# A graph network kernel: Pool's short writes gathered behind each chunk, and more columns gathered by TensorE

## What was changed

Pool issues all gathers of a chunk one after the other, and only then writes: 800 words per partition, once per chunk in the first layer and three times in the others. TensorE gathers 7.8, 6.4, 7.8 and 4.8 columns of a chunk on average in the four layers, where it was 7.2, 6, 7.2 and 4; Pool gathers so many fewer. The buffers of the one-hot matrices and of the result tiles are set to numbers that divide the new sums of columns: three for four in the third layer, and four one-hot buffers for three in the second.

```diff
-PE_COLS = ((7, 7, 7, 7, 8), (6,) * RING, (7, 7, 7, 7, 8), (4,) * RING)
+PE_COLS = ((8, 8, 8, 7, 8), (7, 6, 6, 6, 7), (8, 8, 8, 7, 8), (5, 5, 5, 4, 5))
 PE_MAX = max(max(c) for c in PE_COLS)
-BIT_BUFS = (3, 3, 4, 4)
-LOOK = (3, 3, 4, 4)
-TILE_BUFS = (3, 2, 4, 2)
-TILE_BANKS = ((4, 5, 7), (4, 5), (2, 3, 4, 5), (4, 5))
+BIT_BUFS = (3, 4, 3, 4)
+LOOK = (3, 4, 3, 4)
+TILE_BUFS = (3, 2, 3, 2)
+TILE_BANKS = ((4, 5, 7), (4, 5), (2, 3, 4), (4, 5))
...
-PAUSE = 32
+PAUSES = (1, 3, 3, 3)
...
-        one_hots = [sb(f"one_hot{b}", [P, H1, P], F32R) for b in range(max(TILE_BUFS))]
+        one_hots = [sb(f"one_hot{b}", [P, H1, P], F32R) for b in range(max(LOOK))]
...
-        pause = mz_m[:, 0:PAUSE]
+        pause = mz_m
...
-        def pauses(l, t, r, j):
-
-            per = [sum(J - c for c in cols) for cols in PE_COLS]
-            return t * per[l] + (TURNS * sum(per[0:l]) + sum(J - c for c in PE_COLS[l][0:r]) + j + START)
+        def pauses(l, t, r, k):
+
+            return t * (RING * PAUSES[l]) + (NCH * sum(PAUSES[0:l]) + r * PAUSES[l] + k + START)
...
                             nc.gpsimd.indirect_dma_start(
                                 out=rows[:, r, j * D:(j + 1) * D], out_offset=None, in_=h_table[:, :],
                                 in_offset=bass.IndirectOffsetOnAxis(ap=idx[:, r, j:j + 1], axis=0)).then_inc(rows_gathered[l % 2][r], 16)
-                            pool.wait_ge(paused, pauses(l, t, r, j))
+                        for k in range(PAUSES[l]):
+                            pool.wait_ge(paused, pauses(l, t, r, k))
                             pool.sem_inc(chunk_begun, 1)
                             nc.gpsimd.memset(pause, 0.0).then_inc(paused, 1)
```

## What the kernel has to compute

```python
edge_index = jnp.stack([src, dst])
h = jnp.maximum(_layernorm(x, axis=-1), 0.0)
x = x + _L0_gnn_ref(h, edge_attr_32, src, dst)        # segment_sum(h[src] * pattern, dst) / deg + h
h = jnp.maximum(_layernorm(x, axis=-1), 0.0)
x = x + _L1_gnn_ref(h, edge_index, L1_gnn_Wq, L1_gnn_Wk, L1_gnn_Wv, L1_gnn_Wo)  # attention by edges
h = jnp.maximum(_layernorm(x, axis=-1), 0.0)
x = x + _L2_gnn_ref(h, L2_gnn_W, src, dst)            # segment_sum(h[src], dst) @ W
h = jnp.maximum(_layernorm(x, axis=-1), 0.0)
x = x + _L3_gnn_ref(h, edge_index, edge_weight1, edge_attr_3, edge_attr_5, L3_gnn_W)
```

## Baseline

| | us |
|---|---|
| median of 3 runs | 13442.49 (13427.43 to 13453.2) |
| the profiled execution, its own time | 13453.29 |
| its span in the trace | 13451.4 |
| busy: TensorE matmul | 11950.2 (89%) |
| busy: Pool | 10955.1 (81%) |
| busy: VectorE | 10048.4 (75%) |
| busy: ScalarE | 3409.0 (25%) |

### One profiled run, no edit

One profiled execution on the slowest core, in us unless ns is written; L12 is line 12 of the kernel. 1 busy time (PEld: TensorE's weight loads), 2 busy tenths in 40 slices (PEclk: granted clock), 3 DMA queues, 4 the chain that ended last, 5 costly groups with the idle time before them and its releaser, 6 DMA issues.

```text
span 13451.4 us, 218928 instructions
## 1 busy us (share of the span) xinstructions
PE 11950.2 (89%) x54963; PEld 9726.4 (72%) x54963; DVE 10048.4 (75%) x13610; ACT 3409.0 (25%) x3808; POOL 10955.1 (81%) x19396
## 2 busy tenths in 40 slices
PE   7999999994799999999589999999679999999995
PEld 6888888883577777777478888888656666666663
DVE  8888888886799999999866666666566666666665
ACT  2222222221233333333232222222211111111110
POOL 6888888887888888888578888888878888888885
PEclk9999999996899999999799999999889999999997
DMA  5455545552444444444354445454333333333331
GB/s 179 149 161 163 159 146 163 163 160 62 115 133 132 133 134 132 133 133 133 82 131 130 135 131 136 132 133 132 100 77 82 82 83 82 84 83 82 82 83 48
DMA packets 1246763, 1612.16 MB, mean 120 GB/s; under 512 B 464660, under 2 KB 1064568, under 8 KB 1245720
## 3 DMA queue, kind: packets, MB, share of 16 engines
q10 hardware_dynamic: 586448, 1044.46, 23.7%
q1 hardware_dynamic: 341512, 397.07, 10.7%
q0 software_dynamic: 318144, 165.10, 8.4%
HBM read 1051.24 MB, written 554.30 MB: 119 GB/s over the span
## 4 chain that ended last, share of the span: by engine, by line
issue 28%; PE 25%; POOL 25%; DVE 18%; ACT 2%; POOLq 1%; DVEq 0%; DMA 0%; ACTq 0%; SPq 0%
POOL rows L449 16%; PE psum L621 12%; PE psum L703 10%; POOL work L454 5%; PE psum L694 3%; DVE tile_rows L836 2%; POOL outs L463 2%; DVE psum L1088 2%; DVE psum L1069 2%; DVE work L1085 2%; DVE rows L843 2%; DVE mx L1077 1%; DVE psum L1055 1%; DVE outs L1099 1%; DVE outs L1091 1%
## 5 line engine op out<-in xcount | busy, mean ns | idle before, releaser
L449 POOL DMA_INDIRECT rows<-h_table,idx x9450 | 9149.6, 968 | 2065.1 <-POOL work L454 1647.3
L621 PE MATMUL psum<-h_parts,one_hot 128*128 128x448 f32 x43036 | 9294.9, 375 | 282.0 <-ACT one_hot L500 201.0
L621 PEld LDWEIGHTS psum<-h_parts,one_hot 128*128 128x128 f32 x43036 | 8154.2, 191 | 1194.5 <-DVE tile_rows L836 215.5
L500 ACT ACTIVATE one_hot<-keys 128x896 fp32r<-128x896 bf16 x2178 | 2001.0, 948 | 5362.4 <-PE psum L621 2621.1
L836 DVE TENSOR_TENSOR tile_rows<-psum,h_mask 128x448 f32<-128x448 f32 x3074 | 1909.0, 621 | 1297.0 <-PE psum L621 1006.9
L843 DVE TENSOR_REDUCE rows<-tile_rows 128x32 f32<-128x448 f32 x3074 | 1895.9, 617 | 74.5
L703 PE MATMUL psum<-work,bd_t 128*128 128x512 f32 (+1 forms) x4500 | 1732.4, 512 | 86.6 <-DVE work L1208 85.8
L1208 DVE TENSOR_TENSOR work<-psum,work 128x800 f32<-128x800 f32 x1125 | 1102.3, 989 | 469.9 <-PE psum L694 422.6
L703 PEld LDWEIGHTS psum<-work,bd_t 128*128 128x128 f32 x4500 | 818.1, 193 | 772.0 <-issue 580.9
L454 POOL MEMSET work<- 128x32 f32 x9450 | 1353.4, 143 | 3.0
L493 ACT ACTIVATE one_hot<-bit_hot 128x896 fp32r<-128x896 bf16 x607 | 578.5, 953 | 1537.5 <-DVE bit_hot L815 1523.0
(11 more groups left out here) (178 smaller groups left out, 6009.6 us busy)
## 6 DMA issues: line engine op xcount, KB each, us to landing
keys<-hots ACTq DMA_DIRECT2D x2186, 224.0 KB
keep_in<-keep_flat SPq DMA_DIRECT2D x2000, 100.0 KB
rows<-h_table,idx POOLq DMA_INDIRECT x9450
sums<-outs ACTq DMA_DIRECT2D x375, 400.0 KB
hots<-bit_hot ACTq DMA_DIRECT2D x607, 224.0 KB
attn<-outs ACTq DMA_DIRECT2D x125, 800.0 KB
hots<-work ACTq DMA_DIRECT2D x303, 224.0 KB
edge_in<-pattern_c SPq DMA_DIRECT2D x125, 400.0 KB
```

The costliest lines, as they stand in the source:

```text
L449: nc.gpsimd.indirect_dma_start(out=rows[:, r, j * D:(j + 1) * D], out_offset=None, in_=h_table[:, :], in_offset=bass.IndirectOffsetOnAxis( ...
L500: nc.scalar.activation(one_hots[i % LOOK[l]][:, :, :], loaded_hots[i % BIT_BUFS[l]], ACT.Copy).then_inc(one_hot_cast, 1)
L621: last = nc.tensor.matmul(banks[TILE_BANKS[l][b]][:, 0:H0 * D], one_hots[hot][:, h1, :], h_parts[:, part, h1 * H0 * D:(h1 + 1) * H0 * D], ...
```

## Timing with the edit

Change in run time: +4.1%.

The changed kernel takes 13,994.0 us (median of 8 runs, 13,990.1 to 13,997.8), the kernel before 13,443.4 us (8 runs on the same occasions): a ratio of 1.041, 95% interval 1.0398 to 1.0421. The change makes the kernel 4.1% slower, 551 us.

What follows compares the result with a forecast made beforehand. Both gatherers, Pool and TensorE, were taken as nearly full in each chunk loop; +0.2, +1.3, +1.0 and +2.0 us sum to 4.5 us per chunk, over 125 chunks 560 us, giving 14,000 us (range 13,620 to 14,220 us).

Steps and rivals of the forecast that it cites:

- Removing the short writes gives nothing: All loops: taking away 9,450 short writes gives back little; 0.4 to 0.8 gathers fewer per chunk save 0.5 to 1.1 us.
- The strongest way to the other side: Pool's gathers at 1.0 instead of 1.25 us, TensorE's columns filling gaps: 13,320 us; faster by over 0.2% had chance 0.10.
- Pool's three long writes add some 2 us per chunk: Pool: an 800-word write takes 0.57 us, with 0.17 us of waiting between two; three add some 2 us.
- The second loop's +1.3 us per chunk: Second loop: Pool, nearly full at 24.6 us per chunk, then needs 25.9 us.
- The third loop's +1.0 us: Third loop: Pool, nearly full at 23.2 us per chunk, then needs 24.2 us.
- The fourth loop's +2.0 us: Fourth loop: TensorE's columns add 2.4 us to 26.5 us busy, against 0.6 us of slack; with waiting 29.1 us.
- The first loop's +0.2 us: First loop: TensorE's added columns take 1.8 us per chunk; its 1.9 us of slack absorbs most, 0.2 us left.

## Looking back

### Why the prediction was right or wrong

The forecast was slower, 14,000 us in a range of 13,620 to 14,220 us; measured were 13,994 us (before 13,443 us). The total is right, and in good part by luck: per chunk of the four loops +0.2, +1.3, +1.0 and +2.0 us were forecast, and -0.5, +1.4, +0.9 and +2.4 us measured, and behind three of these lay causes other than the forecast's or errors that cancelled. Of its steps, one held as it stood (the short writes), one had the right cause and too small a size (the long writes), the third loop had the right cause and a size near by luck, the second and the fourth loop came near in size by wrong reasons, and the first missed. All lengths of loops here are from the first to the last start of a sum that VectorE makes in each chunk.

**The main cause.** Two parts of the change, each costing 3.3% by itself, together cost 4.1%. With TensorE's added columns alone the kernel took 13,886 us; with Pool's back-to-back gathers and long writes alone, 13,889 us. They don't add up because a loop is as long as its slower side. The columns set the second loop (3,302 us without the long writes, 3,304 us with them, 3,132 us before) and the fourth (3,763 and 3,762 us, 3,462 us before). What a column costs there is more than its matmuls: VectorE stops for it and then picks rows out of it, 3.1 + 1.3 us in the fourth loop. The three writes set the third (2,966 us; 2,859 us with one write). Of the 542 us between the two traces' spans, 472 us so lie in the two loops that the columns set and 111 us in the one that the writes set; 59 us are gained in the first loop, and 18 us lie outside the loops. Taking two writes per chunk away again gave 104 us, all in the third loop; giving the fourth loop its 4 columns back gave another 410 us.

**Removing the short writes gives nothing: right.** They stood in the 0.30 us that pass anyway between two gathers. The pitch was 1.26 us with them and is 1.25 us without. The strongest way to the other side, gathers at 1.0 us, did not come.

**Pool's three long writes add some 2 us per chunk: right mechanism, under-sized.** I had put a write at 0.57 us, between 0.14 and 0.99 us. It takes 0.774 us, and from the first to the next gather 2.8 us pass, 2.5 us more than between two gathers without a write. With the writes alone the second, third and fourth loop took 126, 206 and 128 us more.

**The second loop's +1.3 us per chunk, put down to Pool: right size, wrong cause.** It measured +1.4 us. But with one write instead of three the loop stayed at 3,302 us, and with six columns in each chunk and one write it took 3,135 us. (The long writes alone, on the old columns, would have given most of the loss too, 3,258 us.) Two chunks in five now have a seventh column on TensorE, and each such chunk takes 28.5 to 30.2 us against 24.7 to 25.2 us for the others, which are no longer than before. The forecast added nothing for TensorE there: of a chunk's 24.6 us it was busy for 22.9 us, and the 1.7 us left seemed room enough for 1.2 us of added matmuls. It is no slack: TensorE idles because VectorE is in the middle of a sequence of scans, and VectorE in turn stops for the added column (3.71 us at most in the changed order, up to 2.7 us with the column moved behind the softmax products) and then picks rows out of it for 1.3 us. Over the whole loop VectorE waited 212 us for columns, against 103 us with six in each chunk, and picked some 64 us longer: 173 us, where the loops differ by 167 us. Moving the column gained nothing (13,900 us against 13,890 us), which points to VectorE's wait and pick, in series, and not to the result buffer or to the half clock that the wait brought. No run took the pick away, so that these two are the whole price rests on this sum.

**The third loop's +1.0 us, put down to Pool: right cause, size by luck.** It measured +0.9 us, and was gone with one write. But the writes cost more than forecast (+206 us, 1.7 us per chunk, before the columns took 0.6 gathers off Pool), and against that went a stop that the forecast had not seen: before, Pool stood still for some 2.8 us once in each turn of five chunks, 24 times in this loop, and with the long writes it no longer does.

**The fourth loop's +2.0 us from TensorE: near, by two errors against each other.** It measured +2.4 us. A column there costs 4.04 us of the loop (404 us for 100 columns), where I took 3.0 us of matmuls less the slack: in 99 chunks VectorE waits 3.1 us for the fifth column (with four columns in each chunk it waits for none longer than 1.9 us), and picks for 1.3 us. Against that, 106 us were gained that I had not seen: before, one chunk in five of that loop lasted 31 to 33 us instead of 26.7 us, with a stop of VectorE of 3.8 us on average for which the trace names no cause, together with packets on the queue that loads instructions. In the changed kernel both are gone. They stayed with long writes on the old columns, and were absent in each of the five kernels with the new columns in the first three loops, with short writes too: so the new columns, with their buffer counts, took them away, and not Pool's shorter loop. How they did it is open. I had also taken the loop's 27.1 us per chunk from the number of Pool's gathers in a stretch, where by the sums it was 27.7 us; the second loop's 24.6 us was 25.3 us in the same way. Pool had run ahead in both, by 105 and 89 us at the end.

**The first loop's +0.2 us: missed.** It is 0.5 us shorter per chunk, 3,012 to 2,953 us. I had set TensorE's new matmuls, 1.8 us, against its 1.9 us of slack and left 0.2 us over; what I left out is that Pool set that loop, and that the change relieves Pool. Before, VectorE waited 342 us in 2,664 us for Pool's gathers, of which there were 17.8 in a chunk, with a stop of about 3 us in each turn; in the changed kernel it waited for none. TensorE's 22.5 us of busy time became 23.8 us and fill a chunk of 23.8 us without any gap. With TensorE's columns alone the loop took 2,956 us, with Pool's new order and one long write alone 2,987 us.

### What to carry to other kernels

Take the length of a loop's step from an instruction that runs once in it on the consuming side, not from the count of a producer that may run ahead in its buffers. Idle time of an engine that exchanges work with another within a step is not room for more work: if the other consumes the added piece in its own fixed order, it can stop for the piece and then spend its own time on it (here 3.1 and 1.3 us for a piece of 3.0 us of matmuls). And of a change with two parts run each alone before naming a cause: here two parts that each cost 3.3% gave 4.1% together, and one loop had two causes of which either was enough for most of its loss.

### What the runs showed of the hardware

- A gather of 128 rows on Pool mostly takes 0.94 us, and the next begins 0.30 us later, whether a write of 32 words stands between them or nothing. A write of 800 words per partition takes 0.774 us, one of 32 words 0.143 us: some 0.82 ns per word.
- Pool in the third loop and VectorE in the fourth stopped for 2.4 to 4.3 us once in a turn, for no cause that the trace names, in the kernels in which the queue that loads instructions had five packets per turn more there. Whole kernels had 642 of its packets before, 529 with the new columns alone, 154 with Pool's short bodies on the old columns, 41 in the changed kernel. Pool's stops came with its long loop body; with the short body and one long write the first and the third loop were 25 and 28 us shorter. VectorE's stops in the fourth loop came with the old columns, whatever Pool's body; without them, on 4 columns, the loop was 106 us shorter, with no change in its own code. That the stop is the loading of the instructions is read from the two falling together, and no run tried it.
- After 2.89 us without a matmul TensorE ran a whole column at a granted clock of 0.50 (1.2 GHz), 5.56 us instead of about 3.0 us, although it had been at 1.00 before. Removing that slow column did not shorten the kernel (13,900 us without, 13,890 us with it).
